# Softplus logarithms written to the two shared PSUM banks, with a new placement of the interleaved pieces

**Profile.** How to read it: one execution, slowest core, us unless ns; L and a number is a source line. 1 busy time by engine, 2 the same in 40 slices (tenths; PEclk the granted TensorE clock), 3 DMA queues, 4 the chain that set the end, 5 groups by cost and what they waited for, 6 DMA issues and landing times.

```text
span 1294.8 us, 20372 instructions
## 1 busy us (share of the span) xinstructions
PE 1173.3 (91%) x7486; PEld 1008.2 (78%) x7486; DVE 874.7 (68%) x1252; ACT 936.8 (72%) x1599; POOL 865.1 (67%) x561
## 2 busy tenths in 40 slices
PE   8898898899979889997998999898879999999995
PEld 6777797788769778976987897788668777777774
DVE  4697888879888988987898888898861111111125
ACT  4899999999899989989898988998921111111115
POOL 1497877877897798889779978998953221211245
PEclk9998999899989999999999999898989999999998
DMA  3144120121212122111211201133302322333345
GB/s 87 51 125 131 40 76 33 43 88 44 65 43 91 41 67 82 50 51 43 82 39 67 69 33 37 48 115 111 111 25 82 69 54 85 94 102 102 93 123 199
DMA packets 62082, 96.89 MB, mean 75 GB/s; under 512 B 9591, under 2 KB 47628, under 8 KB 61854
## 3 DMA queue, kind: packets, MB, share of 16 engines
q1 hardware_dynamic: 51406, 79.13, 18.7%
q0 software_dynamic: 10032, 15.13, 5.2%
q10 hardware_dynamic: 544, 1.31, 0.3%
HBM read 73.47 MB, written 27.65 MB: 78 GB/s over the span
## 4 chain that ended last, share of the span: by engine, by line
PE 59%; ACT 19%; DVE 8%; POOL 7%; issue 5%; DMA 2%; POOLq 0%; DVEq 0%; ACTq 0%; SPq 0%
PE banks L1423 11%; PE banks L1412 11%; PE banks L1094 10%; PE banks L1105 8%; DVE h L1438 6%; ACT decay L780 6%; ACT uT L797 5%; PE banks L1138 5%; POOL ch L632 3%; PE banks L1208 3%; PE banks L1152 2%; PE banks L1117 2%; PE banks L1162 2%; POOL slot_rows L661 2%; PE banks L1184 2%
## 5 line engine op out<-in xcount | busy, mean ns | idle before, releaser
L632 POOL TENSOR_TENSOR ch<-h,c_bc 128x1024 f32<-128x1024 f32 x255 | 601.8, 2374 | 111.2 <-DVE h L1438 95.6
L1438 DVE TENSOR_TENSOR_SCAN h<-decay,carry,banks 128x512 f32<-128x512 f32 x384 | 474.3, 1265 | 73.0 <-PE banks L1094 47.8
L1094 PE MATMUL banks<-ident,uT 128*128 128x128 f32 x2048 | 330.4, 286 | 75.2 <-DVE h L1438 31.0
L780 ACT ACTIVATE decay<-delta,nega 128x512 f32<-128x512 f32 x512 | 359.6, 713 | 31.2 <-DVE h L1438 28.8
L1094 PEld LDWEIGHTS banks<-ident,uT 128*128 128x128 f32 x2048 | 249.3, 146 | 137.2 <-DVE h L1438 68.0
L1105 PE MATMUL banks<-ident,ch 128*128 128x128 f32 x2048 | 315.3, 281 | 1.7 <-POOL ch L632 1.6
L1105 PEld LDWEIGHTS banks<-ident,ch 128*128 128x128 f32 x2048 | 250.6, 146 | 2.4 <-POOL ch L632 2.4
L1066 ACT ACTIVATE hid<-banks,b_sb 128x640 f32<-128x640 f32 x64 | 50.8, 794 | 221.0 <-PE banks L1412 221.0
L726 POOL DMA_INDIRECT y_rows<-eo_w,gidx x35 | 54.3, 1550 | 202.2 <-DVE eo_w L1730 196.9
L1438 DVE TENSOR_TENSOR_SCAN h<-decay,banks 128x512 f32<-128x512 f32 x128 | 150.7, 1208 | 35.7 <-PE banks L1094 31.1
L797 ACT ACTIVATE uT<-dxT_odd,bcT 128x512 f32<-128x512 f32 x232 | 158.5, 710 | 0.0
(11 more groups left out here) (183 smaller groups left out, 1528.4 us busy)
## 6 DMA issues: line engine op xcount, KB each, us to landing
c_bc<-c_rows SPq DMA_DIRECT2D x64, 512.0 KB, 3.7
w_even<-in_w_dram SPq DMA_DIRECT2D x8, 1024.0 KB, 6.9
w_odd<-in_w_dram SPq DMA_DIRECT2D x8, 1024.0 KB, 7.5
slot_rows<-rows POOLq DMA_DIRECT2D x1, 5160.0 KB, 25.9
xg<-slot_rows SPq DMA_DIRECT2D x7, 645.0 KB, 4.3
x_in<-in_x_dram SPq DMA_DIRECT2D x8, 512.0 KB, 6.4
xb<-in_x_dram SPq DMA_DIRECT2D x8, 512.0 KB, 7.3
y_rows<-rows SPq DMA_DIRECT2D x8, 512.0 KB, 6.4
```

The lines of the kernel that those rows point to most:

```text
L632: pool.tensor_tensor(ch[:, j % RC, :, :], h[:, k % RH:k % RH + 2, :], c_bc[:, q % RB, n % 2:n % 2 + 1, :].to_broadcast([P, 2, SEC]), ALU.m ...
L780: act.activation(decay[:, k % RD, :], delta[:, c % 2, g, :], ACT.Exp, scale=nega[:, n % NST, g:g + 1]).then_inc(decay_done, 1)
L1094: mm = pe.transpose(u_ps[k % 2][:, tcol(i)], uT[:, n % 2, i, g * P:(g + 1) * P], ident[:, :])
L1438: dve.tensor_tensor_scan(h[:, k % RH, :], decay[:, k % RD, :], u_ps[k % 2], start, ALU.mult, ALU.add).then_inc(scans, 1)
```

**Starting point.**

| | before |
|---|---|
| median of the runs | 1293.32 us |
| profiled execution, its own time | 1296.53 us |
| its span | 1294.8 us |
| PE busy | 1173.3 us (91%) |
| ACT busy | 936.8 us (72%) |
| DVE busy | 874.7 us (68%) |
| POOL busy | 865.1 us (67%) |
| chain of waits, by engine | PE 59%, ACT 19%, DVE 8%, POOL 7%, issue 5%, DMA 2% |

**Reference program.**

```python
xp = jnp.einsum('bli,pi->blp', x, x_proj_w)
delta = jax.nn.softplus(xp[..., :1] * dt_w[:, 0] + dt_b)
dA = jnp.exp(delta[..., None] * A)
dB = delta[..., None] * Bp[:, :, None, :] * x[..., None]
def step(h, inp):
    dA_t, dB_t, C_t = inp
    h = dA_t * h + dB_t
    return (h, jnp.einsum('bdn,bn->bd', h, C_t))
y = y * jax.nn.silu(z)
```

**Patch.** ScalarE writes the logarithm of sections 1 to 7 to one of the two shared banks and no longer to `soft`. `make_delta` reads it there, and its end is what empties the bank; so the users of delta (`make_dx` and the first decays of a section) now wait for that. The four logarithms of a section are units in the order of the banks, ahead of the transposes of dx and among the z projections. TensorE's count of filled units leaves them out (`fills`). Section 0 still writes to `soft`. The tables are new: most pieces move by one to four steps. Among the larger moves: `shift2` from step 50 to 42, `rstd2` from 39 to 42, `input` (v) from 46 and 48 to 45 and 46, `take_xp` from 40 to 41, `z` from an even spread over 44 to 54 to 43 to 45 and 51 to 53.

```diff
--- before.py
+++ after.py
@@ -52,28 +52,28 @@
 
 
 PLAN = {
-    "xi": [0, 0, 1, 2, 2, 2, 2, 3, 3, 3, 4, 4, 5, 5, 5, 5], "skip": [5, 6, 7, 8], "x1T": [6, 9],
-    "ygT": [10, 11, 12, 13], "conv": [13, 14, 15, 15, 17, 17, 19, 19, 20, 20, 21, 22, 23, 23, 23, 25], "rt": [26],
-    "out": [27, 28, 28, 28, 29, 29, 30, 30, 32, 32, 33, 33, 35, 35, 35, 35], "cnt": [32],
-    "xp": [34, 35, 37, 37, 37, 38, 38, 38], "xpT": [40],
-    "z": [44, 45, 45, 45, 46, 46, 48, 48, 48, 48, 49, 50, 53, 54, 54, 54], "dxT": [56, 57, 58, 58], "xnT": [61, 62],
-    "take_xnT": [0, 0], "halo": [1], "take_xi": [1, 3, 7, 9], "take_x1T": [11, 11], "take_ygT": [12, 12, 13, 14],
-    "rstd1": [19], "norm": [20, 21, 22, 24], "silu": [26], "gate_exps": [32], "take_xp": [40],
-    "abs": [46, 47, 47, 48], "soft": [47, 47, 47, 50], "take_xpT": [43], "rstd2": [39], "x1": [54, 54, 58, 58],
-    "take_dxT": [59, 59, 60, 60], "gate": [5, 6, 6, 6], "stats1": [11, 12, 12, 14],
-    "tap": [18, 18, 20, 20, 24, 24, 26, 26], "choose": [27, 28, 28, 29], "place": [33, 33],
-    "residual": [29, 31, 34, 36], "delta": [51, 51, 52, 53], "take_z": [47, 51, 53, 55], "shift1": [17],
-    "gate_inputs": [29], "gates": [34], "dispatch": [34, 36, 36, 40, 40, 43, 50, 50], "dx": [49, 50, 50, 52],
-    "shift2": [50], "input": [46, 48, 48, 48],
+    "xi": [0, 0, 1, 2, 2, 2, 2, 2, 3, 3, 4, 4, 5, 5, 5, 5], "skip": [5, 6, 7, 8], "x1T": [7, 9],
+    "ygT": [10, 11, 12, 13], "conv": [14, 14, 15, 15, 17, 17, 19, 19, 20, 20, 20, 22, 23, 23, 23, 25], "rt": [25],
+    "out": [27, 27, 28, 28, 28, 29, 30, 30, 32, 32, 33, 33, 35, 35, 35, 35], "cnt": [31],
+    "xp": [35, 36, 36, 38, 38, 39, 39, 39], "xpT": [41],
+    "z": [43, 43, 44, 44, 44, 44, 45, 45, 51, 51, 51, 51, 52, 52, 53, 53], "dxT": [55, 57, 58, 58], "xnT": [61, 62],
+    "take_xnT": [0, 0], "halo": [1], "take_xi": [1, 1, 7, 10], "take_x1T": [9, 12], "take_ygT": [12, 13, 13, 16],
+    "rstd1": [15], "norm": [21, 22, 23, 23], "silu": [26], "gate_exps": [32], "take_xp": [41],
+    "abs": [45, 47, 47, 47], "soft": [46, 47, 48, 49], "take_xpT": [43], "rstd2": [42], "x1": [55, 57, 57, 58],
+    "take_dxT": [59, 59, 60, 60], "gate": [5, 5, 6, 6], "stats1": [11, 11, 13, 14],
+    "tap": [16, 18, 20, 21, 24, 24, 25, 26], "choose": [28, 28, 28, 29], "place": [33, 34],
+    "residual": [31, 31, 34, 36], "delta": [49, 49, 50, 50], "take_z": [44, 45, 52, 54], "shift1": [15],
+    "gate_inputs": [29], "gates": [34], "dispatch": [34, 36, 36, 40, 40, 42, 50, 50], "dx": [47, 49, 50, 50],
+    "shift2": [42], "input": [45, 45, 46, 46],
 }
 LAST_PLAN = {
-    "skip": [6, 6, 7, 7], "x1T": [0, 6], "ygT": [12, 12, 13, 15], "rt": [17], "cnt": [20],
-    "out": [18, 18, 21, 21, 21, 22, 22, 22, 24, 24, 25, 26, 26, 26, 30, 30], "x1T_b": [49, 49], "rt_b": [50],
-    "cnt_b": [58], "take_x1T": [6, 6], "take_ygT": [13, 15, 15, 20], "gate_exps": [19], "silu": [26], "rstd2": [33],
-    "x1": [45, 45, 46, 47], "take_x1T_b": [48, 48], "gate_exps_b": [52], "gate": [5, 5, 5, 6],
+    "skip": [6, 6, 7, 7], "x1T": [0, 6], "ygT": [12, 12, 14, 16], "rt": [17], "cnt": [19],
+    "out": [18, 18, 21, 21, 21, 22, 22, 22, 24, 24, 25, 26, 26, 26, 30, 30], "x1T_b": [46, 48], "rt_b": [50],
+    "cnt_b": [58], "take_x1T": [11, 11], "take_ygT": [13, 15, 15, 20], "gate_exps": [19], "silu": [20], "rstd2": [32],
+    "x1": [44, 45, 46, 47], "take_x1T_b": [49, 49], "gate_exps_b": [61], "gate": [5, 5, 5, 6],
     "choose": [18, 18, 18, 19], "place": [21, 21], "residual": [22, 23, 27, 31], "choose_b": [51, 52, 52, 54],
-    "place_b": [59, 59], "gate_inputs": [15], "gates": [21], "dispatch": [22, 22, 26, 26, 32, 36, 37, 38],
-    "shift2": [34], "gate_inputs_b": [51], "gates_b": [59], "dispatch_b": [61, 62, 63],
+    "place_b": [59, 59], "gate_inputs": [17], "gates": [19], "dispatch": [22, 22, 26, 26, 29, 33, 34, 35],
+    "shift2": [36], "gate_inputs_b": [53], "gates_b": [59], "dispatch_b": [60, 61, 62],
 }
 
 
@@ -111,6 +111,9 @@
             if f < NSEC:
                 order += [("xp", f) for j in due(c, k, "xp") if j == 2 * DG - 1]
                 order += [("xpT", f) for j in due(c, k, "xpT")]
+                for j in due(c, k, "soft"):
+                    order += [("ln", f, j - 1)] if j else []
+                    order += [("ln", f, j)] if j == DG - 1 else []
                 order += [("dxT", f, j) for j in due(c, k, "dxT")]
                 order += [("z", f, j // 4) for j in due(c, k, "z") if j % 4 == 3]
             if c + 2 < NSEC:
@@ -138,6 +141,11 @@
 
 ORDER = unit_order()
 UNIT = {name: n for n, name in enumerate(ORDER)}
+
+
+def fills(name):
+
+    return sum(1 for other in ORDER[:UNIT[name] + 1] if other[0] != "ln")
 
 
 def saved(n):
@@ -420,7 +428,7 @@
             return emptied[UNIT[name] % 2]
 
         def wait_filled(eng, *name):
-            eng.wait_ge(filled, UNIT[name] + 1)
+            eng.wait_ge(filled, fills(name))
 
         def wait_emptied(eng, *name):
             eng.wait_ge(emptied[UNIT[name] % 2], UNIT[name] // 2 + 1)
@@ -602,7 +610,10 @@
                 pool.tensor_scalar(shift2[:, :], shift2[:, :], -1.0, None, ALU.mult).then_inc(shift2_made, 1)
 
             def make_dx(f, g):
-                pool.wait_ge(delta_done, DG * f + g + 1)
+                if f:
+                    wait_emptied(pool, "ln", f, g)
+                else:
+                    pool.wait_ge(delta_done, g + 1)
                 pool.wait_ge(xc_done, DG * (f + 1))
                 pool.tensor_tensor(dx[:, g, 0:SEC], delta[:, f % 2, g, :], xc[:, g, :], ALU.mult)\
                     .then_inc(dx_done, 1)
@@ -774,8 +785,10 @@
         def _(act):
             def exp_decay(k):
                 c, n, g = k // STEPS, k // DG, k % DG
-                if k % STEPS < DG:
-                    act.wait_ge(delta_done, DG * c + g + 1)
+                if k % STEPS < DG and c:
+                    wait_emptied(act, "ln", c, g)
+                if k < DG:
+                    act.wait_ge(delta_done, g + 1)
                 least(act, scans, k - RD + 1)
                 act.activation(decay[:, k % RD, :], delta[:, c % 2, g, :], ACT.Exp,
                                scale=nega[:, n % NST, g:g + 1]).then_inc(decay_done, 1)
@@ -900,7 +913,11 @@
                     act.activation(soft[:, g, 0:SEC], soft[:, g, 0:SEC], ACT.Exp, scale=-1.0).then_inc(soft_exp, 1)
                 else:
                     act.wait_ge(soft_exp, DG * f + g + 1)
-                    act.activation(soft[:, g, 0:SEC], soft[:, g, 0:SEC], ACT.Ln, bias=1.0).then_inc(soft_ln, 1)
+                    result = soft[:, g, 0:SEC]
+                    if f:
+                        least(act, emptied_by("ln", f, g), UNIT["ln", f, g] // 2)
+                        result = bank_of("ln", f, g)
+                    act.activation(result, soft[:, g, 0:SEC], ACT.Ln, bias=1.0).then_inc(soft_ln, 1)
 
             def take_dxT(f, i):
                 wait_filled(act, "dxT", f, i)
@@ -1469,7 +1486,8 @@
                         .then_inc(delta_done, 1)
                     return
                 dve.scalar_tensor_tensor(out=delta[:, f % 2, g, :], in0=delta[:, f % 2, g, :], scalar=0.0,
-                                         in1=soft[:, g, 0:SEC], op0=ALU.max, op1=ALU.add).then_inc(delta_done, 1)
+                                         in1=bank_of("ln", f, g), op0=ALU.max, op1=ALU.add)\
+                    .then_inc(emptied_by("ln", f, g), 1)
 
             def first_conv(n, g):
```

**Estimate beforehand.** In the softplus stretch ScalarE, busy without a gap, was taken to set the pace, not TensorE or VectorE. The terms 8 + 2 - 4 made about 6 us less, 1287 us; the range was 1275 to 1299 us.

**Effect.** Change in run time: +1.4%.

The kernel takes 1312.48 us (median of 4 runs, 1311.47 to 1314.0) against 1293.5 us before: a ratio of 1.0143, with a 95% interval of 1.0126 to 1.0161. The forecast was 1287 us; the kernel became slower by some 19 us, not faster by 6. The profiled execution took 1314.0 us.

What follows compares the result with a forecast made beforehand.

Steps and rivals of the forecast that it cites:

- the cheaper add: In the softplus stretch, the add that makes delta falls from 1640 to near 750 ns; 8 of 25 us gained.
- the wait for the logarithms: In softplus, the third and fourth logarithm wait until VectorE has emptied the banks of the first two; counted as nothing.
- the rest of the tables: The many other moved places in a section; the prediction named no gain or cost for them.
- The row that comes back by DMA: In softplus, v is asked for a step sooner; ScalarE may idle about half a microsecond per section, 4 us lost.
- The shift of the second norm: It comes eight steps sooner, which removes a wait of 0.6 us in half of the sections: 2 us gained.
- The strongest way to the other side: Row and bank waits cost ScalarE 2 us per section, 14 against 10 us gained: near 1297 us; chance of slower 0.25.

**Why the prediction was wrong.**

**The main cause.** The new places in the tables cost the 19 us, not the logarithms in the shared banks. With the old tables and the logarithms in the banks (only the z units regrouped) the kernel took 1292.13 us, 0.998 of the time before (0.9966 to 0.9995); with the new tables and the logarithms back in SBUF it took 1314.24 us, 1.0142 (1.0125 to 1.0159). Two groups of places hold most of it. Putting the pieces of the first 36 steps back gave 1304.56 us; putting VectorE's z copies and adds of delta (and what those force) later gave 1303.54 us; both together gave 1297.83 us, 1.0024. Against the 0.998 with all old places, some 5.7 us stay with the places that were left new.

**What was right: the cheaper add.** It was forecast at 750 ns and takes 686 to 687; before, it averaged 1640 ns in the window that the forecast was read from, with a longest of 2836. VectorE is busy for 18.9 us less, and not 25: of all 28 adds before, ten took 2.0 to 2.8 us and the others under 0.9. With the new tables but the logarithms in SBUF it is back at a median of 960 and a longest of 1759 ns. The Trainium skill, "SBUF — State Buffer", section "Who interferes with whom", says that a VectorE instruction with two inputs in SBUF contends with a GpSimd instruction that reads SBUF, and one with at most one such input, outside the 2-port modes, does not. The trace agrees: before, nine of the ten long adds began while a GpSimd multiplication ran, and outlasted it; with one operand in PSUM 21 of 28 adds begin so, and the longest takes 689 ns. The forecast said that most of the 25 us lie off the path, and took 8. With the old tables and regrouped z units the gain was about 2.7 us (1294.87 to 1292.13).

**The step that failed first: the wait for the logarithms was counted as nothing.** The prediction looked for the wait on ScalarE's side, at the third and fourth logarithm, whose banks VectorE must empty. It came on VectorE's side: the adds of delta were moved from steps 51, 51, 52, 53 to 49, 49, 50, 50, while ScalarE, which was already full there, could not have the logarithms ready sooner. VectorE now stands 32.7 us in all ahead of the adds, more than the 18.9 us that it is busy for less, and it is in order, so the next scan stands too, and with it TensorE's transposes: in one section TensorE was busy for 0.81 of 6 us there, and the z matmuls behind it came in a stretch with a granted clock of 0.64 (from 350 to 810 us the z matmuls take 443 ns on average, before 380). The places make this wait and not the banks: with the new tables and the logarithms in SBUF it was 32.2 us. With the adds two steps later the wait fell to 12.6 us and steps 48 to 51 from 1.50 to 0.25 us above before; the kernel took 1306.86 us. That gave back a third of the loss, some 6 us, and not the 20 us by which the wait fell, since most of it came back as a wait of the scans for ScalarE (between 160 and 880 us, 11.0 us in the new kernel and 28.4 with the adds later).

**The step that failed second: the rest of the tables was taken as neutral.** The prediction priced the row and the shift of the second norm and let the many other moves stand at zero. The new places of the first 36 steps did what such places are for: the first 28 steps of a section became 1.40 us shorter. But ScalarE begins its block of silus and table loads at about the same moment of a section (44.4 us after the section's first scan before, 44.7 after, in section 5), and it makes the `uT` of step 31 behind that block. TensorE had stood there before, too, for 1.8 us in five sections of six, at full clock. Now it came sooner and stood for 1.95 to 3.0 us in five sections of six, and the scan behind the stop began where it had begun (56.6 to 57.5 us after the section's first scan, before 56.8 to 57.7): the gain was gone. Then the next groups of four transposes ran at a granted clock of 0.5 (1.2 GHz), 1.1 us and not 0.6 each, which had not happened behind the stops of 1.8 us. Steps 28 to 35 became 2.66 us longer: the gain was given back nearly twice. The share of the low clock shows in one section that had a stop of 2.25 us both in the new kernel and in the one with the adds two steps later: these steps became 3.17 us longer where the clock fell and 1.56 us where it held. The old places of these steps brought the stop of 1.8 us back and took the low clock away in every section (sections of 114.3 to 118.1 us, where sections 2 to 5 had taken 119.3 to 119.8), and the ratio went from 1.0143 to 1.0072; half of what that gave back lies in steps 44 to 63 and is not explained. Which of the moves brings TensorE to step 31 too soon was not tried singly.

**The row that comes back by DMA** was forecast to cost ScalarE 4 us, or 2 us in each section at the worst; it was taken to land just as ScalarE wanted it, but in the section that this was read from ScalarE had already stood 0.89 us for it. ScalarE's idle time for it rose from 0.9 us to 10.2 us over the kernel. It stands in steps 44 to 47, which became 2.28 us longer: in one section ScalarE stood 1.99 us, and TensorE 1.52 us for the `uT` made behind that. A row that is late makes the logarithms late too, so it may have a share in the first step. What it is worth stays open: moving the projection in front of it a step sooner left v where it was (82.2 to 83.3 us after a section's start), so the kernel's 1313.21 us do not test it. With the two groups of places put back, and the places of the row as in the new tables, ScalarE still stood 6.2 us for it, and only 0.24% was left in all.

**The shift of the second norm** was forecast to give 2 us. GpSimd's share of the chain fell from 7% to 2%, and steps 52 to 63 became 1.56 us shorter in a section, but with the old step of the shift they were 0.62 us shorter too, so its part was not isolated.

**The range.** The strongest way to the other side was put at 1297 us, from 2 us per section. The measured loss was 2.98 us per section on top of a gain that did not come: both groups of places lose time, and with either one alone put back the kernel still took 1303 to 1305 us, outside the range (1275 to 1299 us). The rows at hand held a warning, which the prediction itself told: ScalarE was busy without a gap in the softplus stretch, so logarithms that are asked for two steps sooner could not be there.

**What to carry to other kernels.**

When a change moves many places of a fixed schedule, the moves are the change: look, for each consumer that moves to an earlier step, whether its producer can be ready there, before pricing the cheaper instruction. Time won ahead of an engine that starts its next block at a fixed moment is only a longer stop in front of that block. On TensorE a stop of 2 us can cost more than itself, since the work behind it may run at half clock: here 1.6 us more, with the same stop.

**What the runs showed of the hardware.**

TensorE's granted clock fell to 0.5 after a stop of only 2.25 us (691.84 us in the timeline), but not each time. In sections 1 to 6 of the ten traces of this case, the stop at step 31 was 1.3 to 1.9 us long 29 times, and the clock never fell behind it; it was 1.95 to 3.0 us long 30 times, and the clock fell 26 times (in one section there was no stop). Why it held in the other four is not shown. With the adds of delta two steps later it fell in sections 1 to 3 and not in 4 and 5. The runs of that kernel spread over 10 us, those of the kernel before over 4.6; that the low clock is the reason was not shown, since one run of each kernel has a trace.

ScalarE's logarithm takes 580 ns to PSUM and 616 ns to SBUF for the same 128x512 values. The Trainium skill, "ScalarE: Activation LUTs", section "Step-by-step: what each stage is for", calls PSUM the faster destination; the trace agrees, by 36 ns.
